# Three dummy matmuls, a spread through a diagonal, and half of fc_t on ScalarE's DMA queue, in a two-layer graph kernel

### What is the reference?

```python
h = jnp.maximum(_layernorm(x, axis=-1), 0.0)          # x: 8 x 1024 x 128
feat_proj = (feats @ fc_w + fc_b).reshape(bs, n, HEADS, dim).transpose(0, 2, 1, 3)
q = feat_proj @ q_w + q_b
k = feat_proj @ k_w + k_b
logits = q + jnp.swapaxes(k, -1, -2)
masked = logits + (1.0 - adj_mat[:, None]) * NEG
masked = jax.nn.leaky_relu(masked, negative_slope=0.01)
attn = jax.nn.softmax(masked, axis=-1)
out = attn @ feat_proj
...
out = out @ fp_w + fp_b + feats
```

### What does the change do?

- The second half of head 0's query row no longer comes from `spread_rows(1)` (four float32 matmuls whose weights are a broadcast column of r). ScalarE now rounds r to fp32r, VectorE takes the rest, ScalarE writes four scaled identity blocks of each (`diagonals`), and TensorE multiplies a matrix of ones with the two 512-column buffers. This stands ahead of tile 6 of job 0 instead of tile 4. The diagonals lie in the memory of h0_hi and h0_lo, so the copy into h0_hi now waits for the product.
- Three dummy matmuls of 128 x 128 stand ahead of the second part of `score_weights`.
- fc_t's second half is issued on ScalarE's queue behind the second half of x, and no longer on SyncE's.
- The second part of vecs (128 KB) is loaded behind adj instead of ahead of it.

```diff
--- before.py
+++ after.py
@@ -42,6 +42,7 @@
 HALF_C = math.exp(30.0)
 HALF_SPAN = (1.0 - SLOPE) / 2
 WARM_UP = (16, 2)
+KEEP_WARM = 3
 RING = 16
 R_ROWS = 2
 
@@ -141,6 +142,8 @@
         vecs = sb("vecs", [P, VEC_COLS + P])
         late = sb("late", [P, LATE_COLS])
         ones = sb("ones", [P, P])
+        ones_r = sb("ones_r", [P, P], F32R)
+        r0_hi, r0_lo = sb("r0_hi", [P, T // 2], F32R), sb("r0_lo", [P, T // 2], F32R)
         minus_half = sb("minus_half", [P, T])
         bn_aff = sb("bn_aff", [P, 2, 2])
         bn_tmp = sb("bn_tmp", [P, 2, 2])
@@ -161,6 +164,7 @@
             pass
         x_conv_lo = sb("x_conv_lo", [P, N], F32R)
         h0_hi, h0_lo = (buf.rearrange("p e i -> p (e i)")[:, 0:N] for buf in (conv_hi, conv_lo))
+        diag_hi, diag_lo = h0_hi[:, 0:HALF], h0_lo[:, 0:HALF]
         w_val_hi, w_val_lo = x_conv_hi[:, 0:(H - 2) * D], x_conv_lo[:, 0:(H - 2) * D]
         layer1 = sb("layer1", [P, 3, N])
         x1 = layer1[:, 0, :].rearrange("p (t d) -> p t d", t=T)
@@ -221,7 +225,7 @@
         slot_b = bank_pair(6)
         r0_ps = [banks[:, 2, :], banks[:, 5, :]]
         w_kq_ps, bias_ps = banks[:, 5, :].rearrange("p (h c) -> p h c", h=H), banks[:, 2, 0:H]
-        w_first_ps = banks[:, 0, 0:2 * D]
+        w_first_ps, warm_ps = banks[:, 0, 0:2 * D], banks[:, 1, 0:P]
         kt_ps, km_ps = banks[0:H, 0, 2 * P:3 * P], banks[:, 0, 3 * P:3 * P + H]
         kqv_ps = banks[:, 3:6, 0:3 * (KQ + D)].rearrange("p b (k c) -> p b k c", k=3)
         rt_ps = banks[0:H * T, 3, 0:P]
@@ -271,6 +275,7 @@
         r_half_ready, r_col_ready = sem("r_half_ready"), sem("r_col_ready")
         r_turned, r_turned_read, r_stored = sem("r_turned"), sem("r_turned_read"), sem("r_stored")
         r0_product, w_rest_ready = sem("r0_product"), sem("w_rest_ready")
+        r0_hi_ready, r0_split, diag_ready = sem("r0_hi_ready"), sem("r0_split"), sem("diag_ready")
         r_loaded = [sem(f"r_loaded{i}") for i in range(R_ROWS)]
         z_ready, values_ready, v_scale_ready = sem("z_ready"), sem("values_ready"), sem("v_scale_ready")
         h0_hi_ready, h0_split = sem("h0_hi_ready"), sem("h0_split")
@@ -349,12 +354,10 @@
             fc_cols, fp_cols = (buf.rearrange("p h d -> p (h d)") for buf in (fc_t, fp))
             sp.dma_start(half(fc_cols, 0), half(fc_t_in, 0)).then_inc(fc_loaded[0], 16)
             sp.dma_start(fp_cols[:, 0:2 * D], fp_in[:, 0:2 * D]).then_inc(fp_loaded[0], 16)
-            sp.dma_start(half(fc_cols, 1), half(fc_t_in, 1)).then_inc(fc_loaded[1], 16)
             sp.dma_start(fp_cols[:, 2 * D:], fp_in[:, 2 * D:]).then_inc(fp_loaded[1], 16)
-            sp.dma_start(vecs[:, VEC_FIRST + P:], vecs_in[:, VEC_FIRST:]).then_inc(vecs_loaded[1], 16)
             for i in range(T // 2):
                 sp.dma_start(adj_t[:, 2 * i:2 * i + 2, :], adj_t_in[:, 2 * i:2 * i + 2, :]).then_inc(adj_loaded[i], 16)
-
+            sp.dma_start(vecs[:, VEC_FIRST + P:], vecs_in[:, VEC_FIRST:]).then_inc(vecs_loaded[1], 16)
 
             sp.wait_ge(r_stored, 16)
             for h in range(1, H):
@@ -476,15 +479,17 @@
                     last = pe.matmul(slot, block(h0_lo, t), w_val_hi[:, cols], start=False, stop=True)
                 last.then_inc(z_ready, 1)
 
-            def spread_rows(i):
-
+            def spread_first_rows():
                 pe.wait_ge(r_col_ready, 1)
-                if i == 1:
-                    pe.wait_ge(values_ready, T)
                 for t in range(T // 2):
-                    column = r_col[:, 0, i * T // 2 + t:i * T // 2 + t + 1]
-                    last = pe.matmul(block(r0_ps[i], t), column.to_broadcast([P, P]), ident, start=True, stop=True)
+                    last = pe.matmul(block(r0_ps[0], t), r_col[:, 0, t:t + 1].to_broadcast([P, P]), ident, start=True, stop=True)
                 last.then_inc(r0_product, 1)
+
+            def spread_last_rows():
+                pe.wait_ge(values_ready, T)
+                pe.wait_ge(diag_ready, 1)
+                pe.matmul(r0_ps[1], ones_r[:, :], diag_hi, start=True, stop=False)
+                pe.matmul(r0_ps[1], ones_r[:, :], diag_lo, start=False, stop=True).then_inc(r0_product, 1)
 
             def score_weights(part):
                 pe.wait_ge(fc_loaded[part], 16)
@@ -500,6 +505,8 @@
             turn_h0(2)
             first_value_weights()
             turn_h0(3)
+            for _ in range(KEEP_WARM):
+                pe.matmul(warm_ps, ones[:, :], ones[:, :], start=True, stop=True)
             score_weights(1)
             score_bias()
             pe.wait_ge(w_kq_ready, 1)
@@ -517,7 +524,7 @@
             second_values(4, 5, 6, 7)
             pe.wait_ge(w_rest_ready, 1)
             second_values(0)
-            spread_rows(0)
+            spread_first_rows()
             second_values(1, 2, 3)
             pe.wait_ge(w_rest_ready, 2)
 
@@ -567,7 +574,7 @@
             for j in range(len(JOBS)):
                 h = JOBS[j][0]
                 if h == 0:
-                    attend(j, {4: [turn_query_rows, lambda: spread_rows(1)]} if j == 0 else {})
+                    attend(j, {4: [turn_query_rows], 6: [spread_last_rows]} if j == 0 else {})
                     continue
                 if h == 4:
                     pe.wait_ge(b_out_ready, 1)
@@ -731,6 +738,7 @@
                 return act.activation(dst, src, ACT.Copy)
 
             load_x(act, 1)
+            act.dma_start(half(fc_t.rearrange("p h d -> p (h d)"), 1), half(fc_t_in, 1)).then_inc(fc_loaded[1], 16)
 
             for part, (a, b) in enumerate(LN_PARTS[0]):
                 act.wait_ge(ln_shift_ready, part + 1)
@@ -769,6 +777,9 @@
                 for t in range(T):
                     if h == 1 and t == 0:
                         act.wait_ge(z_ready, 2)
+                    if h == 0 and t == 1:
+                        copy(r0_hi[:, :], r_col[:, 0, T // 2:T]).then_inc(r0_hi_ready, 1)
+                        copy(ones_r[:, :], ones[:, :])
                     if h == 0 and t == 3:
                         query_columns(2, slice(1, H))
                     if t == 0:
@@ -795,9 +806,19 @@
                 act.wait_ge(r_turned_read, 1)
                 act.dma_start(r_dram.rearrange("h (t n) -> (h t) n", t=T), r_turned_sb[:, :]).then_inc(r_stored, 16)
 
+            def diagonals():
+                for cols, buf in ((r0_hi, diag_hi), (r0_lo, diag_lo)):
+                    if buf is diag_lo:
+                        act.wait_ge(r0_split, 1)
+                    for t in range(T // 2):
+                        last = act.activation(block(buf, t), ident, ACT.Copy, scale=cols[:, t:t + 1].bitcast(F32))
+                last.then_inc(diag_ready, 1)
+
             scale_values(0)
+            diagonals()
             store_query_rows()
             scale_values(1)
+            act.wait_ge(r0_product, 2)
             copy(h0_hi, h0_t[:, :]).then_inc(h0_hi_ready, 1)
             for k in range(-1, H - 2):
                 if k >= 0:
@@ -1043,6 +1064,10 @@
                                                         in0=rows[:, span.start - cols.start:span.stop - cols.start],
                                                         scalar=p_col[:, t, h:h + 1], in1=adj_t[:, t, span], op0=ALU.max,
                                                         op1=ALU.mult)
+                        if j == 0 and t == 2:
+                            dve.wait_ge(r0_hi_ready, 1)
+                            dve.tensor_tensor(r0_lo[:, :], r_col[:, 0, T // 2:T], r0_hi[:, :].bitcast(F32), ALU.subtract)\
+                               .then_inc(r0_split, 1)
                         last.then_inc(tile_filled if span.stop == cols.stop else first_cols_filled, 1)
             
             def add_head(j):
```

### Where does the old version spend its time?

One profiled execution on the slowest core, in us unless ns is written; L12 is line 12 of the kernel. 1 busy time (PEld: TensorE's weight loads), 2 busy tenths in 40 slices (PEclk: granted clock), 3 DMA queues, 4 the chain that ended last, 5 costly groups with the idle time before them and its releaser, 6 DMA issues.

```text
span 199.5 us, 3893 instructions; the slowest of 8 cores (198.5 to 199.5 us)
## 1 busy us (share of the span) xinstructions
PE 193.5 (97%) x1559; PEld 186.4 (93%) x1559; DVE 171.3 (86%) x343; ACT 70.6 (35%) x161; POOL 13.3 (7%) x23
## 2 busy tenths in 40 slices
PE   7899999999999999999999999999999999999992
PEld 7899899999999999999999999999999899887892
DVE  0936599999999999999999997867788799999585
ACT  2508290400400304140040040003755894963441
POOL 1150000400000000000000042001111000000000
PEclk9999999999999999999999999999999999999999
DMA  5999449404030120300400000000120011000003
GB/s 149 234 325 333 156 78 335 180 3 105 0 108 0 57 52 0 108 0 0 110 0 0 3 0 0 3 0 0 24 33 14 8 20 15 3 0 0 0 0 105
DMA packets 8304, 12.78 MB, mean 64 GB/s; under 512 B 5152, under 2 KB 5984, under 8 KB 7648
## 3 DMA queue, kind: packets, MB, share of 16 engines
q1 hardware_dynamic: 8064, 12.26, 20.9%
q10 hardware_dynamic: 224, 0.30, 0.4%
HBM read 11.47 MB, written 0.56 MB: 60 GB/s over the span
## 4 chain that ended last, share of the span: by engine, by line
PE 93%; DMA 4%; SPq 1%; issue 0%; DVE 0%; ACT 0%
PE banks L563 58%; PE banks L611 9%; PE banks L663 5%; PE banks L681 4%; DMA fc_t<-in_fc_t 4%; PE banks L725 2%; PE banks L652 2%; PE banks L474 1%; PE banks L475 1%; PE banks L476 1%; PE banks L455 1%; PE banks L461 1%; PE banks L486 1%; PE banks L588 1%; PE banks L581 1%; PE banks L449 1%
## 5 line engine op out<-in xcount | busy, mean ns | idle before, releaser
L563 PE MATMUL banks<-values,ring 128*128 128x129 f32 x1024 | 116.2, 275 | 0.1
L563 PEld LDWEIGHTS banks<-values,ring 128*128 128x128 f32 x1024 | 115.2, 192 | 0.3 <-issue 0.2
L1042 DVE SCALAR_TENSOR_TENSOR ring<-r_row,p_col,adj_t 128x1024 f32<-128x1024 f32 (+2 forms) x72 | 70.6, 1043 | 3.7 <-PE banks L563 3.5
L789 ACT ACTIVATE values<-banks,v_scale 128x128 f32<-128x128 f32 x48 | 13.0, 381 | 31.3 <-PE banks L476 31.3
L1065 DVE SCALAR_TENSOR_TENSOR y<-banks,rden,y 128x128 f32<-128x128 f32 x64 | 17.6, 343 | 0.4
L1042 DVE SCALAR_TENSOR_TENSOR ring<-banks,p_col,adj_t 128x512 f32<-128x512 f32 (+1 forms) x17 | 10.9, 712 | 2.7 <-DMA adj_t<-in_adj_t 2.2
L731 ACT ACTIVATE values<-v_col 128x8 f32<-128x8 f32 x8 | 1.4, 212 | 32.7 <-PE banks L476 32.1
L1166 DVE TENSOR_TENSOR ring<-ring,adj_t 128x1024 f32<-128x1024 f32 x8 | 9.8, 1220 | 0.5 <-ACT ring L909 0.5
L731 ACT ACTIVATE kern_hi_tiles<-ring 128x1024 fp32r<-128x1024 f32 x8 | 8.5, 1060 | 4.3 <-DVE ring L1166 4.2
L1175 DVE TENSOR_TENSOR kern_lo_tiles<-ring,kern_hi_tiles 128x1024 fp32r<-128x1024 f32 x8 | 9.8, 1220 | 0.0
L611 PE MATMUL banks<-conv_hi 128*128 128x256 f32 (+1 forms) x34 | 8.4, 285 | 0.0
(11 more groups left out here) (218 smaller groups left out, 270.1 us busy)
## 6 DMA issues: line engine op xcount, KB each, us to landing
adj_t<-in_adj_t SPq DMA_DIRECT2D x4, 1024.0 KB, 14.4
r_row<-r_rows SPq DMA_DIRECT2D x7, 512.0 KB, 4.9
layer<-in_raw SPq DMA_DIRECT2D x1, 1472.0 KB, 11.1
fc_t<-in_fc_t SPq DMA_DIRECT2D x2, 256.0 KB, 6.3
out_t<-ring SPq DMA_DIRECT2D x4, 128.0 KB, 1.8
fp<-in_fp SPq DMA_DIRECT2D x1, 384.0 KB, 8.6
late<-in_late SPq DMA_DIRECT2D x1, 368.0 KB, 11.6
ring<-x_blocks SPq DMA_DIRECT2D x16, 20.0 KB, 1.9
```

Of the source, the lines that this page charges most:

```text
L563: last = pe.matmul(o_block(j, i), block(scores, first + i), values[h % 4][:, t, :], start=(t == 0 and i % 3 == 0), stop=(t == T - 1), skip ...
L789: act.activation(values[h % 4][:, t, 0:D], slot_b[:, (2 * i + h % 2) * D:(2 * i + h % 2 + 1) * D], ACT.Copy, scale=v_scale[:, t, h:h + 1]) ...
L1042: last = dve.scalar_tensor_tensor(out=ring[:, tile_slot(j, t), span], in0=rows[:, span.start - cols.start:span.stop - cols.start], scalar= ...
```

### How long did it take before?

| | before |
|---|---|
| median of 3 runs (lowest to highest) | 201.07 us (201.06 to 201.63) |
| the profiled execution's own time | 201.25 us |
| its span, slowest core (core 6) | 199.5 us |
| spans of cores 0 to 7 | 199.2, 198.7, 198.5, 198.6, 199.1, 198.9, 199.5, 199.1 us |
| busy on core 6: PE, VectorE, ScalarE | 193.5, 171.3, 70.6 us |
| granted clock, mean of each core | 0.995 to 1.000 |
| PE idle ahead of the second part of `score_weights`, core 6 | 0.80 us |
| VectorE waiting for adj, core 6 | 2.2 us in two waits |

### What was predicted before the run?

Core 6, slowest, is bound by TensorE from 10 us: 0.62 + 0.28 + 0.1 = 1.0, cut to about 0.8. Core 4, where dummies cancel the spread's saving, becomes slowest near 199.2: 0.3 us less, 200.8 us, between 200.2 and 201.4.

### What happened to the run time?

Run time stayed within half a per cent, up by 0.3%.

| | before | after |
|---|---|---|
| median (lowest to highest of 17 runs) | 201.09 us (200.93 to 230.45) | 201.82 us (201.51 to 204.92) |
| ratio, 95% interval | | 1.003 (1.0019 to 1.0042) |
| span of the profiled execution, cores 0 to 7 | 199.2, 198.7, 198.5, 198.6, 199.1, 198.9, 199.5, 199.1 | 199.6, 199.8, 199.1, 199.2, 199.7, 199.2, 199.4, 199.9 |
| first part of `score_weights` starts (mean of 8 cores) | 7.67 us | 8.52 us |
| second part starts (mean) | 9.62 us | 11.04 us |

The kernel became slower by 0.3%, 0.6 us (the medians differ by 0.73 us); the ratio leaves out the few disturbed runs, such as the one of 230.45 us. The loss of 1.39 us lies ahead of 12.3 us, and somewhat more than half of it is won back behind it.

What follows compares the result with a forecast made beforehand.

Steps and rivals of the forecast that it cites:

- The failed step: Ahead of score_weights' second part on core 6: the earlier half of fc_t frees up to 0.80 us of PE's waiting.
- the strongest way to slower: fc_t's moved half delays first half and fp; PE idles some 0.5 us ahead of dummies: about 201.5 us; slower 0.13.
- their cost falls on cores without a wait: On core 4, where PE never waits for fc_t, the dummies add their full 0.67 us and cancel the spread's 0.62.
- core 6 would be spared: On core 6 the dummies fill 0.67 us of the up to 0.80 us freed by the earlier half, leaving 0.1.
- the term: Head 0's second spread: 1.09 us of float32 passes become two fp32r matmuls at 0.47 us, 0.62 us less on every core.
- where the prediction had looked for it: VectorE's second part starts behind tile 6, ending within tenths of PE's need; core 6's sum cut from 1.0 to 0.8.
- The wait for adj: PE's 0.28 us wait ahead of tile 4 of head 0 on core 6 should go, with 128 KB less ahead of adj.

### Why was the prediction wrong: the half on the second queue held up the half that is needed first?

The forecast was 200.8 us, 0.3 us faster, in a range of 200.2 to 201.4. Measured were 201.82 us, 0.3% slower (1.0019 to 1.0042). The failed step is the one in which fc_t's second half arrives earlier on ScalarE's queue and frees 0.80 us of waiting, while fc_t's first half and fp arrive when they always did: the sum put the cost of the move at nothing. It was set aside as the strongest way to slower, with 0.5 us of idle time and 201.5 us; that way came true, and larger.

**The main cause.** fc_t's second half, issued at 1.2 us on ScalarE's queue, shares the DMA engines with the first half, issued at 1.7 us on SyncE's. The first half then takes 6.2 to 7.2 us to land in the changed kernel, 6.7 in the mean, where it took 5.1 before (4.5 to 5.6). With the second half still on ScalarE's queue but issued at about 6 us it took 4.7 to 5.5 us. PE asks for the first half at 7.2 to 8.1 us, so it stood still for 0.9 to 1.3 us on the cores where the profile names the wait (1.31 on the slowest), and the first part of the products with fc_t started 0.85 us later in the mean. In all four profiled kernels that had the early load on ScalarE's queue, with the dummies or the spread or without, it started at 8.50 to 8.76 us in the mean; in the three that had it on SyncE's queue, at 7.26 to 7.67. With the load put back on SyncE's queue and all else of the change kept, the kernel took 201.31 us, a ratio of 1.0002 against 1.003. So the queue is worth 0.28% or 0.56 us of the changed kernel; the intervals of the two ratios (1.0019 to 1.0042, 0.9989 to 1.0015) do not overlap. The Trainium skill, "DMA: Bandwidth & Descriptors", section "Issuing engines are not separate DMA queues", says that DMAs started by different engines run on the same 16 DMA engines and interleave, and that a second issuer saves only the issue time. The trace agrees: on the slowest core the 16 engines were busy all through from 6 to 13 us (shares of 0.99 to 1.03), and in the mean of the cores the second half landed 1.8 us earlier than before, the first half 1.6 us later.

**The dummies.** They were to fill a wait on core 6 (0.80 us for the second half before) and to cost their full 0.67 us on cores like 4. With the new queue no core had a wait there, so all cores paid. Taken out, they gave back 0.27% (ratio 1.0003 against 1.003), 0.54 us, as much as the queue. The start of keys and queries came 1.39 us later: 0.85 from the late first part and 0.67 from the dummies, less the waits for the second half, 0.15 us in the mean, that were gone. The step "their cost falls on cores without a wait" held; that core 6 would be spared did not. Nor does that wait belong to core 6: with the load on SyncE's queue core 0 had one of 0.30 us in the kernel with the dummies, and core 2 one of 0.52 us in the kernel with the new spread alone.

**Together more than apart.** With the new spread in place the queue costs 0.28% with the dummies and 0.19% without; put into the kernel of before as the only edit it took 201.71 us against 201.26, a ratio of 1.0005 (0.9986 to 1.0024), which by itself shows no cost. The dummies cost 0.27% with the queue changed and 0.18% without. The differences between these figures are not resolved by the times, but the traces show a reason for them. VectorE cannot build a score tile before its part of adj has landed, so a PE that comes earlier waits there. In the kernel with the new spread alone, keys and queries start at 10.44 us in the mean and PE then waits for tiles whose adj has not landed: the way from the first tile to the first pair of values is 16.34 us in the mean. In the changed kernel, at 12.33 us, it is 15.62 and adj is there. A first delay is partly paid out of that wait, a second one in full.

**The new spread: the mechanism was right, the size was off.** 0.62 us was forecast, 1.09 for the old eight passes less 0.47 for two fp32r matmuls. The two took 0.47 to 0.48. But 0.20 us of the 1.09 belonged to whatever follows the turning of the query rows: the first spread, eight passes of the same form, takes 0.89, and after the change the 16 passes behind that turn take 1.98 us instead of the 1.79 that the 80 passes at 8.93 us give. So the term is 0.42 us. Another 0.16 us went where the prediction had looked for it: VectorE's second part now starts behind tile 6, and its splits end just as PE asks. With the product moved ahead of tile 5 the way fell from 15.62 to 15.46 us, and 15.89 - 15.46 is 0.43. As changed, the spread is worth 0.27 us there, and the kernel with it and the later load of vecs alone took 201.02 us against 201.26 (ratio 0.9984, 0.9966 to 1.0003).

**The wait for adj: gone, but not for the reason given.** The forecast took off 0.28 us that PE had waited on core 6, because 128 KB less stand ahead of adj. They are gone in the changed kernel, where everything comes later. With only the new spread and the later load of vecs VectorE still waited for adj on every core, and its last such wait ended at 22.1 to 24.5 us, 23.3 in the mean, against 22.8 to 24.4 and 23.5 before. So the 128 KB brought at most some 0.2 us in this one execution, and the delay hid the rest of the wait.

**What stays open.** Behind the first pair the changed kernel is 0.38 us shorter than before, in the mean of the cores' spans. Most of it lies in one place of the second layer, on VectorE: 0.30 us ahead of the message sums that the profile puts down to nothing, and that are not there after the change. On core 4 before:

```profile
153.16 0.57 DVE L1129 TENSOR_TENSOR ring<-banks,b_msg_dist 128x393 f32<-128x393 f32 x1 [0.30 <-issue]
```

and after:

```profile
153.94 0.57 DVE L1154 TENSOR_TENSOR ring<-banks,b_msg_dist 128x393 f32<-128x393 f32 x1
```

The kernel with only the queue changed still has the 0.30 us on all cores, and they are gone on all cores of each kernel with the new spread and the later load of vecs, whatever else it had. So the gain comes with these two edits; no run separates them or shows why. In sum, by means over the cores: 1.39 us later at the keys and queries, 0.46 us less up to the first pair, 0.38 us less behind it. That makes the spans 0.54 us longer, and the measured ratio gives 0.6 us.

### What carries over to other kernels?

In this kernel a second queue added no transfer capacity while the DMA engines were busy: it changed the order, and the load that was moved forward pushed back the loads beside it. Before moving a load, list what PE asks for first, and add the moved bytes ahead of each of those. A dummy in a wait is free only as long as that wait exists on the slowest cores, so price it again after every change of the loads ahead of it, and look at more than one execution, since the wait can fall on another core in the next. When a piece of work is removed, price it by the same work elsewhere in the trace, since a group's length can hold a cost that stays with its neighbour.

### What did the runs show of the hardware?

- A small load issued on an idle queue did not pass a large backlog on the other. 256 KB on ScalarE's queue, issued at 5.9 us behind 4 MB on SyncE's, took 12.9 us on core 3 (9.9 to 12.9 on the eight cores). Up to 10.3 us it moved no packet while SyncE's queue moved 293; no run shows why. The Trainium skill, "DMA: Bandwidth & Descriptors", section "Queues, rings and completion order", says that each DMA engine takes turns between the queues it has work for, packet by packet. From 11 to 15 us the trace agrees, by the profile's count of packets: 126 of SyncE's queue and 113 of ScalarE's. But SyncE's packets held 7.3 KB in the mean (0.92 MB) and ScalarE's 1.9 KB (0.22 MB), so even turns gave the small load a fifth of the bytes.
- After 8.02 us without work for PE the granted clock was 0.50 (1.2 GHz) from 18.8 to 22.0 us and back at 1.00 from 24.5 us on; ahead of the idle stretch, with PE busy from 7.0 to 10.5 us, it was 1.00. The eight passes of `score_weights` took 1.97 us there, and they did so on every core, the shortest of whose idle stretches was 5.21 us.
- At full clock the same eight passes took 1.08 us behind an idle stretch of 1.31 us, and 0.84 to 0.85 behind work. The granted clock stayed at 1.00 on that core, yet the passes took 0.23 us longer. It is not the length of the stretch: with the dummies left out they took 1.08 us behind 0.22 us of idle time, too.
